# A three-layer mixture kernel on 8 cores: both feed-forward stages rewritten, with packed loads and a row-tiled fp32 gather

## What was changed

Both calls of `ffn` get the new form.

- Loads: the tokens come in two halves, nine small tensors are packed in two, and the three attention tensors are issued only after the first result of the second layer. Both `hb` buffers are zeroed at the start.
- Layer norm: ScalarE normalises the second half of the tiles, in two steps (subtract the mean, then scale). TensorE's keep-clock products are issued in portions, at marks in VectorE's chain.
- Logits: each half is turned and multiplied before the next, and marked to the end by VectorE.
- Gather: no split and no `taken`. The turned choice is copied out whole, and each group of 32 token rows is one fp32 product (32 rows, 128 columns), four groups into four banks.
- Layers: the first layer for 8 experts, then the next 8, then the second layer of the first 8, and so on. VectorE adds the first bias and does one set's ReLU of four.
- Results: `R` is written in runs of 16 elements rather than one by one; the turning back uses 6 banks rather than 4; the output is added in pairs of tiles.

```diff
-            keep_clock(nc, ident, ps[7][:, 0:P], 15 + tiles)
+            keep_clock(nc, ident, ps[7][:, 0:P], 20 if opening else 6)
+            for m, products in enumerate((4, 4, 3)):
+                pe.wait_ge(mark, m + 1)
+                keep_clock(nc, ident, ps[7][:, 0:P], products)
...
-            keep_clock(nc, ident, ps[7][:, 0:P], 8)
+            keep_clock(nc, ident, ps[7][:, 0:P], 2)
...
-                for t in range(SIZE):
-                    out = ps[BANKS[q][1][t]]
-                    nc.tensor.matmul(out[:, :], zh[:, SIZE * q + t, :], taken[q][:, t, :, :], start=True, stop=False)
-                    nc.tensor.matmul(out[:, :], zl[:, SIZE * q + t, :], taken[q][:, t, :, :], start=False, stop=True).then_inc(g_full, 1)
+            def gather(q):
+                pe.wait_ge(perm_ready, q + 1)
+                for t in range(SIZE):
+                    for g in range(PER):
+                        rows = slice(GROUP * g, GROUP * g + GROUP)
+                        ins = nc.tensor.matmul(ps[G_BANKS[q][g]][:, P * t:P * t + P], z[rows, SIZE * q + t, :], perm[rows, SIZE * q + t, :], start=True, stop=True)
+                        if t == SIZE - 1:
+                            ins.then_inc(g_full[q], 1)
+            chosen(0)
+            keep_clock(nc, ident, ps[7][:, 0:P], 3)
+            gather(0)
+            chosen(1)
+            gather(1)
...
-            for j in range(INNER_STEPS):
-                for k in range(INNER):
-                    e = INNER * j + k
-                    for s in range(NS):
-                        ins = nc.tensor.matmul(h_bank(j)[F * s:F * s + F, k, :], w1[:, NS * e + s, :], twice(G[:, NS * e + s, :], NG), start=True, stop=True)
-                ins.then_inc(h_full, 1)
-            for j in range(STEPS):
-                second(j)
+            first(0)
+            first(1)
+            second_of(0)
+            first(2)
+            second_of(1)
+            first(3)
+            second_of(2)
+            second_of(3)
...
-            for i in range(tiles):
-                if i >= 4:
-                    pe.wait_ge(rt_by[i % 2], (i - 4) // 2 + 1)
-                for g in range(PER):
-                    ins = nc.tensor.transpose(ps[i % 4][:, P * g:P * g + P], R[:, PER * i + g, :], ident[:, :])
-                ins.then_inc(rt_full, 1)
-                if i >= 2:
-                    give(i - 2)
-            give(tiles - 2)
-            give(tiles - 1)
+            for i in range(min(tiles, TURNED)):
+                turned(i)
+            given = 0
+            for i in range(TURNED, tiles):
+                give(given)
+                turned(i)
+                given += 1
+            for i in range(given, tiles):
+                give(i)
...
+        def keep_results(dve, j):
+            dve.wait_ge(r_full, j + 1)
+            mine = slice(OUTER * NS * j, OUTER * NS * (j + 1))
+            got = r_bank(j)[:, :].rearrange("p (e c) -> p e c", e=OUTER)[:, :, 0:NS * NG].rearrange("p e (s n) -> p n e s", s=NS)
+            nc.vector.tensor_tensor(R[:, :, mine].rearrange("p n (e s) -> p n e s", e=OUTER), got, b2[:, mine].rearrange("p (e s) -> p e s", e=OUTER).unsqueeze(1).to_broadcast([P, NG, OUTER, NS]), ALU.add).then_inc(r_kept, 1)
...
+            act.wait_ge(nm_ready, 1)
+            for t in range(SIZE, tiles):
+                ins = nc.scalar.activation(z[:, t, :], x[:, t, :], ACT.Identity, bias=nm[:, t - SIZE:t - SIZE + 1])
+            ins.then_inc(z_centred, 1)
+            act.wait_ge(z_centred, 1)
+            act.wait_ge(rstd_ready, 1)
+            for t in range(SIZE, tiles):
+                ins = nc.scalar.activation(z[:, t, :], z[:, t, :], ACT.Copy, scale=rstd[:, t:t + 1])
+            ins.then_inc(z_ready[1], 1)
...
-                for s in range(NS):
+                for s in range(BY_ACT):        # 3 of 4
                     rows = slice(F * s, F * s + F)
                     ins = nc.scalar.activation(hb[rows, mine, s, :], raw[rows, mine, :], ACT.Relu)
-                ins.then_inc(h_ready, 1)
+                ins.then_inc(h_by["act"], 1)
...
+                for s in range(BY_ACT, NS):
+                    rows = slice(F * s, F * s + F)
+                    ins = nc.vector.tensor_scalar(hb[rows, mine, s, :], raw[rows, mine, :], 0.0, None, ALU.max)
+                ins.then_inc(h_by["dve"], 1)
+                while done < STEPS and (OUTER * done) // INNER < j:
+                    keep_results(dve, done)
+                    done += 1
```

More of the change, by code:

```diff
@@ L30, in own_tokens, with rsqrt @@
     return every[:, parity].ravel(), every[:, 1 - parity].ravel()
-def rsqrt(nc, dve, step, out, v, tmp, tmp2):
+def rsqrt(nc, dve, step, out, v, tmp, tmp2, mark=None):
     def done(ins):
@@ L102, in ffn @@
     STEPS = NE // OUTER
-    R_BANKS = range(INNER_STEPS, 8)
+    TURNED = 6
     TWICE = max(1, P // (NS * NG))
+    Z_BANKS = (0, 1)
+    LOGIT_BANKS = (2, 3)
+    PERM_BANKS = (0, 1)
+    G_BANKS = ((4, 5, 6, 7), (0, 1, 2, 3))
+    H_BANKS = (4, 5, 6, 0)
+    R_BANKS = (1, 2, 3, 7)
+    TURN_BANKS = (5, 6, 0, 1, 2, 4)
+    Y_BANKS = (7, 3, 0, 1)
+    BY_ACT = NS - 1
     with ExitStack() as ctx:
@@ L127, in ffn @@
         top = sb("top", [P, NG])
-        zero = sb("zero", [P, P])
-        taken = [sb(f"taken{q}", [P, SIZE, PER, P], F32R) for q in range(PARTS)]
         raw = sb("raw", [P, NE, NG])
@@ L135, in ffn @@
         step = sem("step")
[L136 to L141, removed]
+        mark = sem("mark")
+        mean_ready = sem("mean_ready")
+        nm_ready = sem("nm_ready")
+        rstd_ready = sem("rstd_ready")
+        z_centred = sem("z_centred")
+        z_ready = [sem(f"z_ready{q}") for q in range(PARTS)]
         zT_full = sem("zT_full")
@@ L146, in ffn @@
         topped = [sem(f"topped{q}") for q in range(PARTS)]
+        permT_ready = sem("permT_ready")
+        perm_full = sem("perm_full")
         perm_ready = sem("perm_ready")
[L148 to L152, removed]
+        g_full = [sem(f"g_full{q}") for q in range(PARTS)]
+        g_by = {"act": sem("g_by_act"), "dve": sem("g_by_dve")}
         h_full = sem("h_full")
         raw_ready = sem("raw_ready")
-        h_ready = sem("h_ready")
+        h_by = {"act": sem("h_by_act"), "dve": sem("h_by_dve")}
         r_full = sem("r_full")
@@ L176, in _ @@
                 opening["sync"](sp)
+                sp.wait_ge(r_full, 1)
+                opening["sync_later"](sp)
         @block.gpsimd
         def _(pool):
-            nc.gpsimd.memset(zero[:, :], 0.0).then_inc(zero_made, 1)
             if opening:
                 opening["gpsimd"](pool)
[L183 to L188, removed]
                 opening["gpsimd_later"](pool)
@@ L200, in _ @@
                 for t in range(SIZE):
-                    ins = nc.tensor.transpose(turned[:, P * t:P * t + P], z[:, SIZE * q + t, :], ident[:, :])
+                    ins = nc.tensor.transpose(ps[Z_BANKS[q]][:, P * t:P * t + P], z[:, SIZE * q + t, :], ident[:, :])
                 ins.then_inc(zT_full, 1)
-            if loaded:
-                pe.wait_ge(loaded[0], 2 * 16)
-            for q in range(PARTS):
+                if loaded and q == 0:
+                    pe.wait_ge(loaded[0], 16)
@@ L207, in _ @@
                 pe.wait_ge(zT_ready, q + 1)
-                nc.tensor.matmul(ps[BANKS[q][0][1]][:, 0:SIZE * P], wc[:, :], zT[:, columns(q)], start=True, stop=True).then_inc(logits, 1)
-            keep_clock(nc, ident, ps[7][:, 0:P], 8)
-            for q in range(PARTS):
-                chosen = ps[BANKS[q][0][2]]
+                nc.tensor.matmul(ps[LOGIT_BANKS[q]][:, 0:SIZE * P], wc[:, :], zT[:, columns(q)], start=True, stop=True).then_inc(logits, 1)
+            keep_clock(nc, ident, ps[7][:, 0:P], 2)
@@ L228, in second, with first @@
+            chosen(0)
[3 more added lines that the diff above has]
+            gather(1)
+            def first(j):
+                for k in range(INNER):
+                    e = INNER * j + k
+                    for s in range(NS):
+                        ins = nc.tensor.matmul(h_bank(j)[F * s:F * s + F, k, :], w1[:, NS * e + s, :], twice(G[:, NS * e + s, :], NG), start=True, stop=True)
+                ins.then_inc(h_full, 1)
             def second(j):
-                pe.wait_ge(h_ready, (OUTER * j) // INNER + 1)
+                for by in ("act", "dve"):
+                    pe.wait_ge(h_by[by], (OUTER * j) // INNER + 1)
@@ L238, in second, with second_of @@
                 ins.then_inc(r_full, 1)
-            pe.wait_ge(g_kept, tiles)
+            def second_of(block):
+                for j in range(STEPS):
+                    if (OUTER * j) // INNER == block:
+                        second(j)
             if loaded:
                 pe.wait_ge(loaded[1], 4 * 16)
-            for j in range(INNER_STEPS):
-                for k in range(INNER):
-                    e = INNER * j + k
-                    for s in range(NS):
```

(138 more changed lines are left out.)

101 lines of the change are left out of this document (53 added, 48 removed).

## The computation

```python
def ffn(x, Wc, bc, W1, b1, W2, b2):            # b=4, s=1024, d=128
    g = Wc.shape[1]                             # 32 experts, 4 sets
    grouped = x.reshape(b, s // g, g, d)
    logits = einsum('bntd,des->bntes', grouped, Wc) + bc
    logits = logits + linspace(0, 1e-6, g).reshape(-1, 1, 1)
    perm = (logits == max(logits, axis=-3, keepdims=True))
    permuted = einsum('bntd,bntes->bnesd', grouped, perm)
    inner = relu(einsum('bnesd,esdf->bnesf', permuted, W1) + b1)
    result_permuted = einsum('bnesf,esdf->bnesd', inner, W2) + b2
    return einsum('bnesd,bntes->bntd', result_permuted, perm)

x = x + 0.5 * ffn(layernorm(x), ...)
x = x + attention(layernorm(x) * gamma, ...)    # 16 heads, 2 null keys, ALiBi, causal
x = x + 0.5 * ffn(layernorm(x), ...)
```

## Baseline

| what | us |
|---|---|
| time, median of 3 runs | 278.23 (277.83 to 279.46) |
| the profiled execution, its own time | 277.42 |
| its span, slowest core | 275.7 (cores 272.4 to 275.7) |
| PE busy in the span | 238.2 (86%) |
| DVE busy | 195.5 (71%) |
| ACT busy | 163.5 (59%) |
| POOL busy | 102.8 (37%) |

### One profiled run, no edit

One profiled execution on the slowest core, in us unless ns is written; L12 is line 12 of the kernel. 1 busy time (PEld: TensorE's weight loads), 2 busy tenths in 40 slices (PEclk: granted clock), 3 DMA queues, 4 the chain that ended last, 5 costly groups with the idle time before them and its releaser, 6 DMA issues. The chain is left out here.

```text
span 275.7 us, 7281 instructions; the slowest of 8 cores (272.4 to 275.7 us)
## 1 busy us (share of the span) xinstructions
PE 238.2 (86%) x2727; PEld 209.9 (76%) x2727; DVE 195.5 (71%) x528; ACT 163.5 (59%) x414; POOL 102.8 (37%) x266
## 2 busy tenths in 40 slices
PE   6487468988966999999999999999999979687693
PEld 6456367588855888988988988889889869476682
DVE  1759328575759778989899799799798783566253
ACT  7115482343363885958959959859679664233601
POOL 7051627310073745547537437456462000130000
PEclk9959959968976899999999999999999999999799
DMA  4798910000000000000000000000000000000001
GB/s 94 163 295 291 335 37 0 2 1 2 0 0 1 0 2 2 1 4 4 0 2 2 0 2 2 1 5 0 2 0 4 2 0 2 0 2 1 6 0 42
DMA packets 4100, 9.05 MB, mean 33 GB/s; under 512 B 1504, under 2 KB 3296, under 8 KB 3680
## 3 DMA queue, kind: packets, MB, share of 16 engines
q1 hardware_dynamic: 4064, 8.58, 10.6%
HBM read 8.31 MB, written 0.26 MB: 31 GB/s over the span
## 5 line engine op out<-in xcount | busy, mean ns | idle before, releaser
L834 ACT ACTIVATE a_prob<-a_prob,a_neg_max 128x1024 f32<-128x1024 f32 (+3 forms) x64 | 52.7, 826 | 26.8 <-DVE a_neg_max L934 26.8
L934 DVE CUSTOM_DVE_ANT_0 a_prob<-a_ring,dist,a_null_min 128x512 f32<-128x512 f32 (+1 forms) x64 | 44.6, 736 | 6.5 <-PE a_ring L709 6.4
L717 PE MATMUL a_ring<-ident,a_prob 128*128 128x128 f32 x320 | 41.1, 276 | 1.6 <-DVE a_probT L920 1.6
L717 PEld LDWEIGHTS a_ring<-ident,a_prob 128*128 128x128 f32 x320 | 35.7, 142 | 5.5 <-issue 3.2
L735 PE MATMUL a_outT<-a_probT,a_v 128*64 128x128 f32 x640 | 36.9, 274 | 0.0
L735 PEld LDWEIGHTS a_outT<-a_probT,a_v 128*64 128x64 f32 x640 | 34.7, 137 | 2.8 <-issue 2.7
L827 ACT COPY a_probT<-a_ring 128x512 f32<-128x512 f32 (+1 forms) x56 | 26.3, 564 | 8.0 <-PE a_ring L717 8.0
L600 POOL TENSOR_TENSOR a_unit<-a_vectors,a_rnorm 128x512 f32<-128x512 f32 x22 | 22.4, 1046 | 20.0 <-DVEq L992 18.8
L624 POOL TENSOR_TENSOR a_square<-a_vectors 128x512 f32<-128x512 f32 x21 | 21.9, 1042 | 17.5 <-ACT a_vectors L855 15.0
L763 PE MATMUL a_ring<-wh,a_xh 128*128 128x256 f32 (+2 forms) x72 | 25.2, 350 | 1.2 <-DVE a_xl L1020 1.2
L920 DVE COPY a_probT<-a_ring 128x512 f32<-128x512 f32 (+1 forms) x40 | 21.8, 578 | 5.8 <-PE a_ring L717 5.8
(11 more groups left out here) (171 smaller groups left out, 489.5 us busy)
## 6 DMA issues: line engine op xcount, KB each, us to landing
w<-in_W SPq DMA_DIRECT2D x2, 2048.0 KB, 13.5
w_all<-in_w_qkv SPq DMA_DIRECT2D x1, 1728.0 KB, 22.1
x<-in_x SPq DMA_DIRECT2D x1, 512.0 KB, 5.2
wo<-in_w_out SPq DMA_DIRECT2D x1, 512.0 KB, 18.2
dist<-in_dist SPq DMA_DIRECT2D x1, 512.0 KB, 22.6
wqT<-in_w_qT SPq DMA_DIRECT2D x1, 512.0 KB, 23.5
out_x<-x SPq DMA_DIRECT2D x1, 256.0 KB, 2.8
wc<-in_Wc SPq DMA_DIRECT2D x1, 64.0 KB, 4.0
```

The source lines that it names most:

```text
L717: ins = nc.tensor.transpose(bank[:, P * (j % 4):P * (j % 4) + P], prob[t][:, h, P * j:P * j + P], ident[:, :])
L834: nc.scalar.activation(p, p, ACT.Exp, bias=neg_max[a][:, t, h:h + 1], scale=-1.0, accum_out=row_sum[a][:, t, h:h + 1]).then_inc(exp_done[t ...
L934: nc.vector.tensor_tensor_reduce(out=prob[t][:, h, first:end], in0=bank[:, 0:end - first], in1=dist[:, N - wide(t) + first:N - wide(t) + e ...
```

## Measured

Run time went down by 3.5%.

The changed kernel takes 268.23 us (median of 4 runs, 268.05 to 269.8) where the kernel before takes 278.58: 10.35 us less, a ratio of 0.9648 with a 95% interval of 0.9615 to 0.9682. The profiled execution has a span of 266.2 us on its slowest core (core 7) and 259.8 to 266.2 over the cores.

The account below looks back on a forecast made before the run. No engine is full in the feed-forward stages, so the length of their chains of short steps sets the end. 4 + 3.5 + 1.8 + 3.4 = 12.7 us off 278.2 gave 265.5 us, range 260.5 to 271.5.

Parts of the forecast that it names:

- The front of the first stage: First stage up to first layer: logits some 2 us earlier, then 7.5 us instead of 9.6; together about 4 us less.
- The danger that the gather's products of 32 rows would run one behind the other: Row-tiled fp32 products not side by side; with issue gaps and half clock, about 280 us; slower given 0.04.
- The two layers: First stage, 18.5 us: ReLUs hidden behind the second layer, store under TensorE's pace, issue gaps staying in part; 3.5 us less.
- The tail: End of the first stage, 8.2 us: six banks in place of four remove waits; 1.8 us less.
- The last stage: Second feed-forward stage: layers 1.5 us less, front 1.2 us, tail 0.7 us; 3.4 us in the sum.
- the attention between them is untouched, and what the stages lose the span should lose: Attention between the two feed-forward stages: unchanged, so the stages' whole 12.7 us should come off the span.

## Looking back

### Why the prediction was right, and where it was not

The prediction was 265.5 us in a range of 260.5 to 271.5; measured were 268.23, against 278.58 before. The direction held, and so did the sizes of the first stage's front, of its layers and of the last stage. The tail gave less than half of its forecast, one step failed, and the layers' gain came by another mechanism than the one named.

**The main cause.** The first feed-forward stage ends 9.0 us earlier on the mean of the cores. 4.26 us of that lie ahead of the first small product of the first layer, and 3.94 us in the two layers. In the layers the cause is shown. The idle gaps of TensorE that the profile calls "issue" fell there from 5.25 to 1.17 us, and only 0.2 us of what is left lies among the 256 small first-layer matrix passes, where all 5.25 us lay before. With the turns of 8 experts undone and the attention transfers put back to the front, gaps and layers were nearly those of before again (5.32 and 18.85 us, against 5.25 and 19.21), although store, ReLUs and gather kept their new form. Either of the two alone keeps the layers short (15.59 us with the turns alone, on four cores, and 15.19 with the late transfers alone). The gaps are waits for instructions: each of 81 gaps that the first stage's layers have in the eight profiled executions, apart from those behind a ReLU that GpSimd held up, ended 1.02 to 1.57 us after a 16 KB packet of an instruction queue had landed. TensorE passes 128 small products, as many as lie between two such gaps, in 1.3 us. Without the turns the next packet started 1.0 to 1.6 us after the place of the first gap with the late transfers, and 2.9 to 4.5 us after it with the early ones. The turns put slower work between the bursts of small products, and the late transfers let the packet come sooner. In the last stage, where the DMA engines are busy at about 1%, the turns alone count: 14.25 us without them, 12.12 with them. There every core had one such gap of 1.9 to 2.5 us among the small products, both before and without the turns, and none with them.

In the time of the whole kernel these two parts count for much less than in the layers. Without the turns alone it took 266.88 us, without the late transfers alone 269.0, and without both 269.43, against 268.23 with both, and all these intervals overlap. The mean of the cores' spans was 2.4 us longer without both.

**The front of the first stage, forecast at 4 us, gave 4.26.** With the gather of before put back alone the first product came 1.14 us later, and the kernel took 270.63 us, 2.4 us more. (The gather's own stretch became 1.8 us longer; the step ahead of it happened to end 0.7 us earlier in that run.) The other 3.1 us came with the halves in turn, ScalarE's part of the norm, the warmer TensorE and the packed loads; these were not parted from each other. The danger that the gather's products of 32 rows would run one behind the other did not come about: 16 of them (32 passes) took 1.17 us, where 16 passes of full height (8 products) took 2.05 us. The Trainium skill, page "TensorEngine Tiling (Array Packing)", section "Key Properties", says that tiles of the array load and multiply independently of each other; the trace agrees with that.

**The two layers, forecast at 3.5 us, gave 3.94, by another mechanism.** The prediction gave the credit to the ReLUs hidden behind the second layer and to the shorter store, and expected the issue gaps to stay in part. It was the gaps that went. With neither the turns nor the late transfers, the new store and the shared ReLUs left the layers at 18.85 us against 19.21, and those 0.36 us are within what the cores differ among themselves (17.5 to 20.3 us). With the store's old element order put back alone the kernel took 269.17 us in place of 268.23, within the intervals; between two cores with full clock and no gap, one of each kernel, it cost the first stage's layers 0.6 us. The ReLUs were not hidden whole: TensorE waits 1.1 to 1.4 us for them ahead of the first second-layer pass. That the layers' total came near the forecast is in good part luck.

**The tail, forecast at 1.8 us, gave 0.82.** On the cores with full clock it went from 8.21 to 6.78 us, 1.43 less; on three cores TensorE ran at the lower level there and it took 8.4 us. No run put four banks back, so the share of the six banks in the 1.43 us is not shown.

**The last stage, forecast at 3.4 us, gave 3.07** (0.69 at its front where 1.2 were expected, 1.87 in the layers where 1.5 were, 0.51 in its tail where 0.7 were).

**The step that failed:** "the attention between them is untouched, and what the stages lose the span should lose". Of 12.1 us that the stages lost, 1.8 were given back there. 0.76 us is a new wait. The attention can start only when GpSimd has split its weights, a 7.5 us instruction that begins after ScalarE's rounding, and that in turn comes behind the last ReLUs. Before, the split was through at 50.5 us, well ahead of the last token at 55.6; now both come at 46.6, and on four cores the split is the later by 1.1 to 1.8 us. They are cores with the short tail: on the mean of all, tail and wait together took 8.47 us before and 8.41 after, so this wait swallowed the tail's gain. The other 1.07 us is the attention itself, 182.63 to 183.70 us. In its first 40 us the granted clock was lower on the mean (the sum of what was missing from full clock: 6.1 us before, 7.3 after), after that it was full in both. What makes it lower there was not tested. An attempt to start the split earlier failed for another reason: it then ran beside a ReLU of VectorE, which took 5.2 to 7.4 us in place of 0.29, and the kernel took 272.43 us.

### What to carry to other kernels

Two changes that remove the same loss hide each other: undone one at a time each looks worthless, and only the run with both undone shows what they do to the stage (layers of 15.3, 15.6, 15.2, but 18.9 us). Whether that reaches the end of the kernel is another question, and here most of it did not. When an engine stands idle and no semaphore explains it, look among the DMA queues for packets of instructions, and count the instructions between two such gaps. When a stage is shortened, look at what the next one waits for besides its data; work that ran unseen beside the old stage can outlast the new one. Before moving a long GpSimd instruction forward, look at which VectorE operations it will then run beside: one that reads and writes SBUF can stand for its whole length.

### What the runs showed of the hardware that was not expected

- A burst of small matrix products can run out of instructions. TensorE passes 128 of them, with their weight loads, in 1.3 us. In all 81 gaps of the first stage's layers (those behind the long ReLU of the next point apart) it went on 1.02 to 1.57 us after a 16 KB packet of the queue "q8 instruction" had landed. Without the turns of 8 experts the gaps sum to 2.63 us with the attention transfers delayed and to 5.32 us with them at the front; the longest was 5.44 us. A break between bursts does not by itself prevent them: with the old gather put back, all eight cores had a gap of 2.1 to 3.0 us within a burst of 64.
- A VectorE `TENSOR_SCALAR` on 32x256 fp32, SBUF to SBUF, took 6.82 us beside a GpSimd instruction of 7.48 us, and 0.29 us otherwise. A `TENSOR_TENSOR` that reads PSUM took its usual 0.43 us beside the same instruction. The profile counts this wait as VectorE's busy time, not as idle.
- The same 16 passes of the second layer took 3.65 us at the lower clock level and 2.05 us at full clock. In the kernel before, TensorE was busy for 1.53 of the 6 us from 30 to 36 us, and the granted clock was 0.60, 0.50 and 0.76 of full in the three stretches of 3 us from 33 us on. How long the lower level lasted differed from core to core (first-stage layers of 12.8 to 18.4 us within one execution).
